# Block-masked heads in tiles of 110 tokens and unmasked heads in pairs, in an attention and mixture-of-experts kernel

## The edit

- Attention A gets a function of its own, `attend_pairs`. Two heads lie in one q and one k tile, one in partitions 0 to 63 and one in 64 to 127, and each max or score unit is two matmuls, one of each half. The transposes of the context and of the maxima go through a slot of `p_max`, and `p_sc` has three banks.
- In attention B the fixed heads are cut into five tiles of 110 tokens (five blocks of 22), masks are rows of q and k, and the special keys of four heads share one bank of 128 partitions. The strided heads keep their units.
- The projection stores k once per use (six row blocks, not three) and v with 9 columns per head, not 32. One bf16 conversion moves from VectorE to ScalarE. For the fixed heads v is computed by tiles of 110.
- The setup of the attend stages clears less, the row clear on GpSimd falls away, and part of the constants is made on the chip.

```diff
+FIXED_Q = 5 * STRIDE
+FIXED_T = -(-SEQ // FIXED_Q)
+FIXED_W = FIXED_T * FIXED_Q
+SPACE = P // HG
+SPECIALS = len(range(STRIDE - 1, SEQ, STRIDE))
+KEY_W = FIXED_W + SPACE
+MAX_W = FIXED_Q + SPECIALS
+FIXED_BLOCK_VALS = FIXED_T * HG * VC
+FIXED_VALS = FIXED_BLOCK_VALS + P
...
+        n_stores = len(REPEATS) + 2
...
-                    dve.wait_ge(rest_ready[u], 2 * i + z + 1)
-                    dve.tensor_copy(parts[:, u, z, 1, 0:SEQ], rest[:, u, z, :]).then_inc(mid_ready[u], 1)
...
+                for z in range(2):
+                    act.wait_ge(rest_ready[u], 2 * i + z + 1)
+                    act.copy(parts[:, u, z, 1, 0:SEQ], rest[:, u, z, :]).then_inc(mid_ready[u], 1)
...
+                r = 0
+                for times in REPEATS:
+                    sp.dma_start(k_by_seq[b][:, r:r + times], parts[:, u, 1, 0:times, :]).then_inc(stored[u], 16)
+                    r += times
...
+                    for t in range(FIXED_T):
+                        pe.matmul(p_v[0:FIXED_Q, u, HALF * t:HALF * (t + 1)],
+                                  xT[:, u, FIXED_Q * t:FIXED_Q * (t + 1)], w["v"][:, HALF:P], start=True, stop=True)
...
+def attend_sparse(nc, name, scratch, ctx_out, identity, identity_bf, masks, penalties):
...
+                dve.memset(qs[v][0:MROW], 0.0)
+                dve.memset(ks[v][0:MROW], 0.0)
+                dve.tensor_copy(qs[v][MROW:P], penalties[fixed[v]][MROW:P, 0:qs[v].shape[2]]
+                                .rearrange("p (o t) -> p o t", o=1).to_broadcast([P - MROW] + list(qs[v].shape[1:])))\
+                   .then_inc(setup[v], 1)
...
+                if fixed[v]:
+                    first, end = (FIXED_T + 1) // 2 * half, ((FIXED_T + 1) // 2, FIXED_T)[half]
+                    col = FIXED_T * j
+                    last = dve.tensor_reduce(neg_max[0:FIXED_Q, v, col + first:col + end],
+                                             p_max[0:FIXED_Q, m // 2 % 2, half, 0:MAX_W * (end - first)]
+                                             .rearrange("p (t c) -> p t c", c=MAX_W), AX.X, ALU.max, negate=True)
...
-                    pool.memset(qs[v][MROW:MROW + 3, :, :], 0.0).then_inc(rows_cleared, 1)
...
+                    tiles = range((FIXED_T + 1) // 2 * half, ((FIXED_T + 1) // 2, FIXED_T)[half])
+                    for z, t in enumerate(tiles):
+                        out = p_max[0:FIXED_Q, m // 2 % 2, half, MAX_W * z:MAX_W * (z + 1)]
+                        q = qs[v][rows, j, FIXED_Q * t:FIXED_Q * (t + 1)]
+                        pe.matmul(out[:, 0:FIXED_Q], q, ks[v][rows, j, FIXED_Q * t:FIXED_Q * (t + 1)],
+                                  start=True, stop=True)
+                        last = pe.matmul(out[:, FIXED_Q:MAX_W], q, ks[v][rows, j, FIXED_W:FIXED_W + SPECIALS],
+                                         start=True, stop=True)
...
+                if fixed[v] and s == 0:
+                    for j in range(HG):
+                        last = pe.matmul(out[SPACE * j:SPACE * (j + 1), :], ks[v][rows, j, FIXED_W:KEY_W],
+                                         qs[v][rows, j, 0:SEQ], start=True, stop=True)
+                elif fixed[v]:
+                    for t in range(FIXED_T):
+                        first, end = fixed_tile(t)
+                        last = pe.matmul(out[0:FIXED_Q, first:end], ks[v][rows, s - 1, FIXED_Q * t:FIXED_Q * (t + 1)],
+                                         qs[v][rows, s - 1, first:end], start=True, stop=True)
...
+                    if number == 0:
+                        last = pe.matmul(p_ctx[:], vs[v][:, FIXED_BLOCK_VALS:FIXED_VALS], probs[:, prob(v, 0), :],
+                                         start=True, stop=False, skip_group_check=True)
+                    else:
+                        by_tile = vs[v][:, 0:FIXED_BLOCK_VALS].rearrange("p (t j c) -> p t j c", j=HG, c=VC)
+                        for t in range(FIXED_T):
+                            first, end = fixed_tile(t)
+                            for j in range(HG):
+                                last = pe.matmul(p_ctx[VW * j:VW * j + VC, first:end], by_tile[0:end - first, t, j],
+                                                 probs[0:end - first, prob(v, 1 + j), first:end], start=False,
+                                                 stop=(t == FIXED_T - 1), skip_group_check=True)
...
+def attend_pairs(nc, name, scratch, ctx_out, identity, identity_bf):
...
+        NBUF, NP, NBANK = 4, 8, 3
+        qs = [ph.sb(f"qs{v}", [P, PAIRS, SEQ], BF16) for v in range(NBUF)]
+        ks = [ph.sb(f"ks{v}", [P, PAIRS, SEQ], BF16) for v in range(NBUF)]
...
+            dve.memset(p_ctx[:], 0.0).then_inc(ctx_cleared, 1)
+            for v in range(NBUF):
+                for g in range(2):
+                    last = dve.memset(ks[v][TILE * g + TILE // 2:TILE * (g + 1)], 1.0)
+                last.then_inc(setup, 1)
...
+                dve.tensor_reduce(neg_max[:, v, :, m // TPB, m % TPB], p_max[:, slot(c, m + (m >= TURN))],
+                                  AX.X, ALU.max, negate=True).then_inc(max_done, 1)
...
+            def sides(v, rows):
+                for g in range(2):
+                    yield g, qs[v][TILE * g:TILE * g + rows], ks[v][TILE * g:TILE * g + rows]
+            def max_unit(k, c, m):
+                n, v, use = at(k, c, 2)
+                j, qt = m // TPB, m % TPB
+                if m == 0:
+                    pe.wait_ge(loaded[v], 16 * LOADS * (use + 1))
+                if m == TURN + 1:
+                    if inside(k, c, -1):
+                        pe.wait_ge(normalised, at(k, c, -1)[0] + 1)
+                    if inside(k, c, 1):
+                        pe.wait_ge(rows_copied, at(k, c, 1)[0] + 1)
+                else:
+                    wait(pe, max_done, MAXU * n + m - (1 if m != TURN else 0))
+                for g, q, key in sides(v, DATA):
+                    last = pe.matmul(p_max[:, slot(c, m + (m >= TURN)), g, :], q[:, j, qt * P:(qt + 1) * P],
+                                     key[:, j, :], start=True, stop=True)
+                last.then_inc(max_scores, 1)
+            def score_unit(k, c, s):
+                n, v, use = at(k, c)
+                kt, j = s // PAIRS, s % PAIRS
+                if s == 0:
+                    pe.wait_ge(max_landed[v], 32 * (use + 1))
+                wait(pe, exps, EXPS * n + 2 * s - (1 if s > 0 or c % 4 != 1 else 0))
+                for g, q, key in sides(v, DATA + 3):
+                    last = pe.matmul(p_sc[:, bank(c, 2 * s + g), :], key[:, j, kt * P:(kt + 1) * P], q[:, j, :],
+                                     start=True, stop=True)
+                last.then_inc(scores, 1)
+            def value_products(k, c, kt, m=0):
+                n, v, use = at(k, c, m)
+                if kt == 0:
+                    pe.wait_ge(v_loaded[v], 16 * (use + 1))
+                pe.wait_ge(exps, EXPS * n + HG * (kt + 1))
+                if kt == 0:
+                    wait(pe, ctx_copied, n)
+                for j in range(HG):
+                    last = pe.matmul(p_ctx[VW * j:VW * j + VC, :], vs[v][:, kt, j, :],
+                                     probs[:, exp_place(kt, j) % NP, :], start=(kt == 0), stop=(kt == TPB - 1))
+                last.then_inc(products, 1)
+            def turn(k, c):
+                free = at(k, c, 2)[0]
+                if inside(k, c, 2):
+                    wait(pe, max_done, MAXU * free + TURN - 1)
+                else:
+                    pe.wait_ge(max_done, MAXU * NG)
+                    wait(pe, normalised, at(k, c, -1)[0])
+                if inside(k, c, 1):
+                    n, v, _ = at(k, c, 1)
+                    pe.wait_ge(split_step, 4 * (n + 1))
+                    pe.transpose(p_max[:, slot(c, TURN), 1].bitcast(BF16)[:, 0:P], max_parts[:, v, :],
+                                 identity_bf[:]).then_inc(rows_ready, 1)
+                if inside(k, c, -1):
+                    pe.wait_ge(ctx_copied, at(k, c, -1)[0] + 1)
+                    for t in range(TPB):
+                        last = pe.transpose(p_max[:, slot(c, TURN), 0, t * P:(t + 1) * P],
+                                            ctx_sb[:, t * P:(t + 1) * P], identity[:])
+                    last.then_inc(ctx_turned, 1)
+            def step(k, c):
+                for s in range(MAXU):
+                    if s == TURN:
+                        turn(k, c)
+                    if inside(k, c, 0):
+                        score_unit(k, c, s)
+                    if s == 1 and inside(k, c, -1):
+                        value_products(k, c, TPB - 1, -1)
+                    if s in (3, 5, 7) and inside(k, c, 0):
+                        value_products(k, c, (s - 3) // 2)
+                    if inside(k, c, 2):
+                        max_unit(k, c, s)
+            pe.wait_ge(ctx_cleared, 1)
+            pipeline(pe, step, first=-2)
...
+                for g in range(2):
+                    heads = slice(PAIRS * g, PAIRS * (g + 1))
```

(85 more changed lines are left out.)

524 lines of the change are left out of this document (379 added, 145 removed).

## The program it belongs to

```python
scores = jnp.einsum('bhqd,bhkd->bhqk', q, k) * scale
# attention B only: heads 0-7 strided, heads 8-15 fixed; stride = int(sqrt(512)) = 22
causal  = j <= i
strided = causal & ((i - j < stride) | (j % stride == i % stride))
fixed   = causal & ((j // stride == i // stride) | (j % stride >= stride - 1))
scores  = jnp.where(head_mask[None], scores, neg_inf)
attn = softmax(scores)            # maximum subtracted, all in float32
out  = jnp.einsum('bhqk,bhkd->bhqd', attn, v)

x = x + attention_a(layernorm(x))
x = x + ffn(layernorm(x))
x = x + attention_b(layernorm(x))
x = x + ffn(layernorm(x))
```

## The kernel as it stood

| what | value |
|---|---|
| measured time, median of 3 | 2661.54 us |
| profiled execution, its own time | 2659.74 us |
| its span in the profile | 2657.6 us |
| TensorE matmul busy over the span | 2179.4 us (82%) |
| VectorE / ScalarE busy | 1693.9 us (64%) / 1311.0 us (49%) |
| GpSimd busy | 738.3 us (28%) |
| mean granted TensorE clock | 0.914 |
| bytes moved by DMA | 207.70 MB |

### One profiled run, no edit

One profiled execution on the slowest core, in us unless ns is written; L12 is line 12 of the kernel. 1 busy time (PEld: TensorE's weight loads), 2 busy tenths in 40 slices (PEclk: granted clock), 3 DMA queues, 4 the chain that ended last, 5 costly groups with the idle time before them and its releaser, 6 DMA issues. The chain is left out here.

```text
span 2657.6 us, 53585 instructions
## 1 busy us (share of the span) xinstructions
PE 2179.4 (82%) x15371; PEld 1148.7 (43%) x15532; DVE 1693.9 (64%) x3413; ACT 1311.0 (49%) x2529; POOL 738.3 (28%) x1116
## 2 busy tenths in 40 slices
PE   2759999999999996669982549999999998649994
PEld 1412322323233224546641325555555555545662
DVE  5877777777777766654437765565665654773443
ACT  1327777777777773213321316656556565313331
POOL 1422222222222210056641532222222221025662
PEclk9869999999999998579996869999999999659997
DMA  6921111111111100131124842222222221031115
GB/s 179 351 85 52 51 50 50 52 52 51 55 50 50 50 31 0 28 61 42 43 59 141 326 167 79 74 76 76 77 76 75 78 73 35 0 65 39 42 42 143
DMA packets 128988, 207.70 MB, mean 78 GB/s; under 512 B 19840, under 2 KB 72576, under 8 KB 128768
## 3 DMA queue, kind: packets, MB, share of 16 engines
q1 hardware_dynamic: 120192, 188.56, 23.1%
q0 software_dynamic: 8704, 17.98, 2.6%
HBM read 118.80 MB, written 86.11 MB: 77 GB/s over the span
## 5 line engine op out<-in xcount | busy, mean ns | idle before, releaser
L491 DVE TENSOR_REDUCE Aa_neg_max<-Aa_p_max 128x2 f32<-128x1024 f32 x512 | 618.6, 1223 | 158.6 <-PE Aa_p_max L592 145.0
L570 ACT ACTIVATE Aa_probs<-Aa_p_sc 128x512 f32<-128x512 f32 x1024 | 591.3, 600 | 215.2 <-PE Aa_p_sc L613 175.8
L570 ACT ACTIVATE Ba_probs<-Ba_p_sc 128x512 f32<-128x512 f32 (+3 forms) x768 | 368.0, 493 | 259.5 <-PE Ba_p_sc L618 186.2
L613 PE MATMUL Aa_p_sc<-Aa_qs,Aa_ks 128*128 128x512 bf16 x961 | 361.7, 386 | 16.2 <-ACT Aa_probs L570 2.7
L592 PE MATMUL Aa_p_max<-Aa_ks,Aa_qs 128*128 128x512 bf16 x1006 | 308.1, 387 | 43.7 <-DMA Aa_ks<-k_parts 30.6
L632 PE MATMUL Aa_p_ctx<-Aa_probs,Aa_vs 128*32 128x512 f32 x2048 | 272.8, 604 | 5.8 <-ACT Aa_probs L570 0.7
L613 PE MATMUL Ba_p_sc<-Ba_qs,Ba_ks 128*128 128x128 bf16 (+3 forms) x1104 | 254.7, 270 | 27.7 <-DMA Ba_qs<-Ba_max_rows 21.6
L613 PEld LDWEIGHTS Aa_p_sc<-Aa_qs,Aa_ks 128*128 128x128 bf16 x1024 | 93.3, 96 | 411.6 <-ACT Aa_probs L570 388.4
L486 DVE TENSOR_REDUCE Ba_neg_max<-Ba_p_max 128x1 f32<-128x128 f32 (+3 forms) x512 | 219.6, 484 | 47.6 <-PE Ba_p_max L601 46.9
L491 DVE TENSOR_REDUCE Ba_neg_max<-Ba_p_max 128x2 f32<-128x386 f32 x256 | 142.8, 558 | 165.1 <-PE Ba_p_max L597 161.9
L618 PE MATMUL Ba_p_sc<-m_masks,all_identity_bf 128*128 128x128 bf16 (+1 forms) x1024 | 203.5, 239 | 0.8
(11 more groups left out here) (329 smaller groups left out, 3693.8 us busy)
## 6 DMA issues: line engine op xcount, KB each, us to landing
v_strips<-Bp_strips SPq DMA_DIRECT2D x16, 1280.0 KB, 5.7
Ba_vs<-v_strips SPq DMA_DIRECT2D x64, 320.0 KB, 4.3
v_strips<-Ap_strips SPq DMA_DIRECT2D x16, 1024.0 KB, 5.0
Aa_vs<-v_strips SPq DMA_DIRECT2D x64, 256.0 KB, 3.4
k_parts<-Bp_parts SPq DMA_DIRECT2D x16, 480.0 KB, 2.8
Ba_ks<-k_parts SPq DMA_DIRECT2D x64, 120.0 KB
q_parts<-Ap_parts SPq DMA_DIRECT2D x16, 384.0 KB, 2.7
k_parts<-Ap_parts SPq DMA_DIRECT2D x16, 384.0 KB, 2.7
```

The costliest lines, as they stand in the source:

```text
L491: last = dve.tensor_reduce(neg_max[:, v, col:col + 2], p_max[:, m % 2, :, 0:width], AX.X, ALU.max, negate=True)
L570: act.activation(probs[:, s % NP, first:end], p_sc[:, s % 2, first:end], ACT.Exp)\
L613: last = pe.matmul(p_sc[:, s % 2, first:end], ks[v][:, j, kt * P:(kt + 1) * P], qs[v][:, j, first:end], start=True, stop=not masked)
```

## Measured

The edit saved 4.6% of the run time.

The kernel now takes 2539.8 us (median, 2537.4 to 2544.3) against 2662.6 us for the kernel before in the same comparison: a ratio of 0.9541, 95% interval 0.9525 to 0.9558. That is 4.6% faster. The profiled execution took 2537.4 us, with a span of 2535.6 us against 2657.6 us, a mean granted clock of 0.919 against 0.914.

A forecast was written before the change was run, and what follows sets the result against it. The prediction took TensorE to set the pace in both attend stages and transfers to bound the projections. Savings of 70 + 45 + 22 + 18 = 155 us took 2661.5 us to about 2507 us, range 2430 to 2600.

The forecast's parts named there:

- the largest term: Attend A: paired score matmuls in different array halves need about half their time; 12.9 to 11.8 us a group, 70 us saved.
- one term that was 15 us too small: Attend A: the pairs were to save 64 x 1.1 = 70 us.
- three that were 48 us too large: Attend B 45 us, the projections 22 us, and setup and constants 18 us saved.
- The reason given for the new limit: Attend A: VectorE and ScalarE, both at about 11 us a group with normalisation, copies and waits, become the limit after TensorE.
- the fixed heads lose the mask matmuls and three of four special units: Attend B: these removed matmuls, with slightly smaller VectorE reductions, were to save 0.7 us a group, 45 us.
- the strided half bounds each step: Attend B: strided units stay, so their half of the work limits each step; estimated saving 0.7 us a group, 45 us.
- The projections: Projections A and B are bound by transfers; fewer stored bytes give about 15 us and 7 us.
- The setup before attend A: Before attend A: VectorE clears tiles for 21.7 of 25 us; most of this setup goes, 13 us.
- all setup: Setup before attend A 13 us, plus setup and constants of B perhaps 5 us: 18 us saved.
- The way to slower: Attend stages: TensorE no longer filled, clock falls to mean 0.7, kernel near 2800 us; slower by over 0.2%: chance 0.04.

## Looking back

### Why the prediction was right, and where it was wrong

**The direction and the size.** The forecast was 2507 us with a range of 2430 to 2600; measured was 2539.8 us. The forecast saving of 155 us came out as 122 us. The mechanism of the largest term was right; that the sum came so near is in part luck, because one term that was 15 us too small and three that were 48 us too large together partly cancelled.

**The main cause is that two score matmuls run at once in attend A.** The prediction said that TensorE set the pace there, and that two matmuls in different halves of the array need about half the time. That is so. With the two matmuls of each pair put in the same half, and nothing else changed, attend A took 893.6 us and not 725.6 us (about 19 us of that at its start, where the granted clock was 0.50 and not 1.00), and a group took 13.92 us and not 11.6, at a clock of 1.00 in both. With attend A put back alone, the kernel took 2625.1 us, so the new attend function carries 85.3 of the 122 us. The trace shows it unit by unit: in the kernel before, one matmul of 512 columns took 0.39 us and two in a row 0.59 us; in the kernel after, a pair takes 0.39 us. The Trainium skill, "TensorE: Matmul & The Clock Gate", section "Part 3: Packing small matmuls — row/col tiling", says that matmuls in different row groups of the array run concurrently; by that the second one should be nearly free, and the trace agrees (0.38 to 0.39 us for two, the length of one). Start us and length us, two entries of the kernel before and one of the kernel after:

```profile
499.67 0.39 PE L613 MATMUL Aa_p_sc<-Aa_qs,Aa_ks 128*128 128x512 bf16 x1
...
501.21 0.59 PE L592 MATMUL Aa_p_max<-Aa_ks,Aa_qs 128*128 128x512 bf16 x2
```

```profile
510.15 0.39 PE L993 MATMUL Aa_p_max<-Aa_ks,Aa_qs 48*128 48x512 bf16 x2
```

**How much a group of attend A gains was a little underestimated.** The forecast was 11.8 us a group and 70 us; it came to 11.6 us a group inside the loop and 85 us. The reason given for the new limit, VectorE and ScalarE at about 11 us each, was wrong in both parts. VectorE is not the limit: with its reductions shortened from 1222 to 688 ns the groups stayed at 11.6 us. ScalarE is not full either: it is busy 235.9 us of 300, which is 9.1 us of the 11.6. Sixteen exponentials of 0.60 us add up to more than they take, because neighbouring ones overlap. What is left is ScalarE's work and its waits for TensorE, as in this stretch of the kernel after (start us, length us):

```profile
505.52 1.59 ACT L966 ACTIVATE Aa_probs<-Aa_p_sc 128x512 f32<-128x512 f32 x3
...
507.15 0.61 PE L1036 MATMUL Aa_p_max<-all_identity,Aa_ctx_sb 128*128 128x128 f32 x4
...
507.69 0.39 PE L1004 MATMUL Aa_p_sc<-Aa_qs,Aa_ks 51*128 51x512 bf16 x2
508.20 1.08 ACT L966 ACTIVATE Aa_probs<-Aa_p_sc 128x512 f32<-128x512 f32 x2 [1.08 <-PE Aa_p_sc L1004]
```

ScalarE waits for TensorE's score pairs four times a group, 64.5 us in 26 groups or 2.5 us each. TensorE in its turn waits for ScalarE's exponentials before it may issue a score pair, 41.3 us in the same 300 us. ScalarE's longest wait, 1.08 us, falls where TensorE issues the transposes ahead of the next score pair. That these mutual waits and this order set the 11.6 us is read from the trace; no run changed them.

**Attend B was overestimated: 45 us forecast, 21.9 us measured.** The step that failed is "the fixed heads lose the mask matmuls and three of four special units", taken as 0.7 us a group; it is 0.34 us. Two things ate it. First, the max units (the matmuls whose row maxima VectorE takes) of the fixed heads hardly got shorter on TensorE, though their columns fell from 16 x 321 to 20 x 133 a group. The starts of matmuls in a max unit before and after (two tiles of 128 with mask and specials; three tiles of 110 with specials):

```profile
1808.20 0.22 PE L594 MATMUL Ba_p_max<-Ba_ks,Ba_qs 128*128 128x128 bf16 x1
1808.25 0.22 PE L595 MATMUL Ba_p_max<-m_masks,all_identity_bf 128*128 128x128 bf16 x1
1808.31 0.19 PE L597 MATMUL Ba_p_max<-Ba_ks,Ba_qs 128*128 128x65 bf16 x1
1808.34 0.22 PE L594 MATMUL Ba_p_max<-Ba_ks,Ba_qs 128*128 128x128 bf16 x1
```

```profile
1810.66 0.21 PE L649 MATMUL Ba_p_max<-Ba_ks,Ba_qs 117*110 117x110 bf16 x1
1810.71 0.18 PE L651 MATMUL Ba_p_max<-Ba_ks,Ba_qs 117*110 117x23 bf16 x1
1810.74 0.23 PE L649 MATMUL Ba_p_max<-Ba_ks,Ba_qs 117*110 117x110 bf16 x1
1810.81 0.18 PE L651 MATMUL Ba_p_max<-Ba_ks,Ba_qs 117*110 117x23 bf16 x1
1810.84 0.23 PE L649 MATMUL Ba_p_max<-Ba_ks,Ba_qs 117*110 117x110 bf16 x1
```

A tile took 0.14 us before, which is its 321 columns at 2.4 GHz, and takes about 0.10 us now, where its 133 columns are 0.055 us. With 20 tiles for 16, that is 2.0 us for 2.2 us a group. With the 23-column matmuls issued twice, each with its weight load, four groups took 41.3 us and not 40.0, 0.033 us for each added one, so the small ones are paid by the piece. The Trainium skill, "TensorEngine Tiling (Array Packing)", section "Instruction Overhead", gives each matmul an overhead of about 60 cycles and says one column takes as long as sixty; at 2.4 GHz that would be 0.025 us, an estimate, and the run's 0.033 us is a third more. The trace shows what else a piece holds, its weight load. Each matmul of a max unit has one, first in the kernel before (128 columns), then in the kernel after (110 columns):

```profile
1808.31 0.10 PEld L594 LDWEIGHTS Ba_p_max<-Ba_ks,Ba_qs 128*128 128x128 bf16 x1
1808.34 0.10 PEld L595 LDWEIGHTS Ba_p_max<-m_masks,all_identity_bf 128*128 128x128 bf16 x1
```

```profile
1810.66 0.13 PEld L651 LDWEIGHTS Ba_p_max<-Ba_ks,Ba_qs 117*110 117x110 bf16 x1
1810.71 0.13 PEld L649 LDWEIGHTS Ba_p_max<-Ba_ks,Ba_qs 117*110 117x110 bf16 x1
1810.76 0.13 PEld L651 LDWEIGHTS Ba_p_max<-Ba_ks,Ba_qs 117*110 117x110 bf16 x1
1810.81 0.13 PEld L649 LDWEIGHTS Ba_p_max<-Ba_ks,Ba_qs 117*110 117x110 bf16 x1
```

Loads of 110 columns start 0.05 us apart whatever the matmul between them, and two of them are the 0.10 us of a tile; loads of 128 columns follow each other after 0.03 us where the matmul is short. So the trace points to the weight loads as what a tile of 110 pays for; no run changed the width alone.

Second, most of what was gained came in the two of four steps that score fixed heads (19.9 to 19.1 us, against 21.4 to 21.0 us for the two strided ones), and there VectorE's reductions of the strided heads, which fall in just those steps and were not touched, stood in the way: with them narrowed to every second key, these two steps took 17.1 us and attend B was 29.7 us shorter. That part of the prediction, that the strided half bounds each step, was right, and its cost was put too low. The transfer of the maxima, on which two steps of four now wait 0.7 to 0.8 us, is a small cause at most: with that wait removed the stage gained only 4.9 us.

**The projections were overestimated: 22 us forecast, 1.9 us measured (5.8 gained in A, 3.9 lost in B).** For both, the prediction took a DMA share of 0.90 and more as the limit. In A it is one of two: with 0.39 MB of k less to store per sequence the stage went from 73.7 to 65.4 us, with VectorE busy 20.00 of 20 us in one of its windows. The bytes did fall: the three stores of a sequence of A were 1024, 384 and 384 KB (of 1024 bytes), 1.84 MB and not the prediction's 1.79, so the new 1.47 MB are 20% less, and those of B fell by 13% from 2.20 MB and not 2.14. But in A the rate fell too, from about 350 to about 300 GB/s, and the packets were smaller (24594 for 20.85 MB between 60 and 130 us, and 17782 for 24.63 MB before); no run tested whether that is the reason. In B the share did not mean a limit: with half of the k stores left out and its share down to 0.55 the stage took 107.1 us and not 105.5. In the kernel before, the trace already said so. In projection A ScalarE waited 45.9 us for the v store; in projection B it waited 0.2 us for it between 1455 and 1535 us, and TensorE waited for VectorE's strips instead (32.6 us). B's own work grew, which may be why it got slower (no run took this back): for v, 288 records of matmuls of 64 columns stand where 128 of 128 columns stood, and VectorE adds the bias in eight operations per sequence, not five.

**The setup before attend A was priced by how busy VectorE was, not by what the first matmul waited for.** The prediction took VectorE's 21.7 busy of 25 us (145 to 170 us, in the kernel before) as clearing that would mostly go, 13 us. In that window about 13.4 us were clears and 9.4 us already reductions of the first groups. Two clears a buffer stayed, and each of them, of 1024 bf16 elements on 32 partitions, takes 912 ns, as long as one of 1024 four-byte elements on 128 partitions before: the clears and fills of q and k fell from 14.3 to 7.3 us. Nor was that the whole path: the first max matmul ended its wait on the first loads of k, 30.6 us in the kernel before and 26.9 us after. The stretch got 4.2 us shorter. With 4.3 us at the very start (a clear of the v strips of 3.47 us became 1.02 us) and 5.4 us around the mixture and the constants of B, less 0.9 us before attend B, all setup gave 13.0 us of the 18 us forecast.

**The way to slower did not happen.** TensorE's busy share in attend A fell from 97% to 82%, and the granted clock was 1.00, which is 2.4 GHz, from 180 to 900 us. In attend B it was 1.00 from 1600 to 2000 us. The drop to 0.7 that would have given 2800 us had no sign in either attend stage.

### What to carry to other kernels

Where matmuls contract over no more than half the partitions and one stage is bound by them, put two independent ones in different halves of the array: here it was worth 1.3 us of every 12.9 us, until ScalarE and TensorE waited for each other. Count small matmuls by the piece, with their weight loads, and not by their columns: in the max units of the fixed heads, tiles of 110 without masks took 2.0 us a group where tiles of 128 with masks took 2.2. Take an engine's busy time from its busy column or a window, not from count times mean, where its instructions overlap. A high DMA share, or a busy engine in a window, is not yet a limit; look first at which wait ends last there, and at what the busy time is made of.

### What the hardware showed that was not expected

- Weight loads of 110 columns took longer than those of 128 (tile view of the kernel after; ns min/median/max):

```profile
L649 PEld LDWEIGHTS Ba_p_max<-Ba_ks,Ba_qs x640: 125/130/216, 1491.0 to 2111.0; 117*110 117x110 bf16 x160
...
L659 PEld LDWEIGHTS Ba_p_max<-Ba_ks,Ba_qs x512: 95/98/152, 1469.7 to 2089.0; 108*128 108x128 bf16 x171
```

130 ns and 98 ns. The Trainium skill, "TensorE: Matmul & The Clock Gate", section "Weight-path perf modes — Fast Weight Load (FWL) and DoubleRow", ties a faster load to exactly 128 weights that aren't float32, and the two medians agree. By that rule tiles of 110 lose it. No run here prices it by itself.

- In attend A, with VectorE's row maxima taken over every second key, its busy time fell from 86.5 to 50.0 of 100 us while every other engine kept its own to within 1.1 us, at the same clock (the kernel after first, 500 to 600 us):

```profile
500.00:600.00 100.00, 81.52 (x597) 19.39 (x596) 86.49 (x94) 79.14 (x156) 7.78 (x36) 1.00 0.15 42
```

```profile
500.00:600.00 100.00, 80.49 (x599) 19.80 (x595) 50.04 (x96) 78.19 (x156) 6.91 (x32) 1.00 0.14 42
```

An engine that was busy 86% of the time was no limit at all in this stage.
